# Two graph layers over a dense 8192 x 8192 matrix: opening, change of layers and end rebuilt, features split into two tiles

## What was changed

- The tile `feats` becomes two: `hhi` (`[P, 64, 256]`) and `xw` (`[P, 64, 258]`, xw and the ones). The low part of h goes into `xw`'s memory seen as `[P, 64, 256]`, so every weight tile of layer 2 begins at a multiple of 512 bytes within its tensor; before, consecutive blocks lay 2056 bytes apart.
- Opening: GpSimd adds the two halves of a chunk, and the mean is one matmul of 512 columns instead of two. Four loads of adj go out among the last chunks, and their splits are done during the opening. The loads of x move from the end of the opening into layer 1.
- Change of layers: the low parts of h come back in two loads during layer 1's last group and six in layer 2's first, on two semaphores; the rest of layer 2's accumulators, norms and products moved to other PSUM banks, so that the first two batches need none of the banks of layer 1's last group; the small tensors of the last normalisation are placed in PSUM.
- End: the last batch finishes one half of the features before the other, and evacuation, transposes, additions and stores go by parts.

```diff
-        feats = sb("feats", [P, J, ROW], F32R)
+        hhi = sb("h_high", [P, J, D], F32R)
+        xw = sb("xw_and_ones", [P, J, D + 2], F32R)
...
+        h_rest = xw[:].rearrange("p j e -> p (j e)")[:, 0:J * D].rearrange("p (j d) -> p j d", d=D)
+        halves = hlo[:].bitcast(F32).rearrange("p t d -> p (t d)").rearrange("p (s e) -> p s e", s=2)
...
-        u_ps = ps[:, 0:2, :]
+        def u_ps(k, j):
+            return ps[:, 1, :] if k < INCS else ps[:, 6 + j, :]
         def norm_ps(q):
-            return ps[:, 2 + q, :]
+            return ps[:, q, :]
         def acc2_t(q, f):
-            return ps[:, 4 + 2 * q + f, :]
+            return ps[:, 2 + 2 * q + f, :]
+        h_last = ps[:, 4:6, :].rearrange("p b (t d) -> p (b t) d", d=D)
+        last = {"sums": in_psum(256, (TILES, 3)), "mv": in_psum(272, (TILES, 2)), "rt": in_psum(288, (2, TILES)),
+                "sq": in_psum(304, (2, TILES)), "r0": r0[:], "ra": in_psum(336, (2, TILES)),
+                "rb": in_psum(352, (2, TILES)), "rc": in_psum(368, (2, TILES)), "deg": deg[:],
+                "deg2": ps[:, 1, 400:400 + TILES]}
...
         # sync engine
-            for b in range(PARTS):
-                load_adj(0, b)
-            for i in range(1, G // XTS):
-                for q in range(XTS):
-                    sp.wait_ge(binary_ready, XTS * (i - 1) + q + 1)
-                    load_xt(XTS * i + q, q)
-            for b in range(PARTS, SLOTS):
+            for c in range(XTS, G):
+                sp.wait_ge(binary_ready, c - XTS + 1)
+                load_xt(c, c % XTS)
+                if c >= G - 2 * EARLY and c % 2:
+                    load_adj(0, (c - G + 2 * EARLY) // 2)
+            for b in range(EARLY, SLOTS):
                 load_adj(0, b)
...
         # gpsimd
+            for c in range(G):
+                pool.wait_ge(xt_in[c % XTS], 16 * (c // XTS + 1))
+                if c > 1:
+                    pool.wait_ge(mean_ready, c - 1)
+                nc.gpsimd.tensor_tensor(halves[:, c % 2, :], xt_buf[c % XTS][:, 0:GW], xt_buf[c % XTS][:, GW:2 * GW],
+                                        ALU.add).then_inc(halves_added, 1)
...
         # scalar engine
+            for c in range(G):
+                act.wait_ge(xw_ready, c + 1)
+                nc.scalar.activation(xw[:, c * TILES:(c + 1) * TILES, 0:D],
+                                     xw_banks(c % 2).rearrange("p b (t d) -> p (b t) d", d=D),
+                                     ACT.Copy).then_inc(xw_stored, 1)
+                if c >= G - EARLY - 1 and c < G - 1:
+                    split_hi(0, c - G + EARLY + 1)
...
             def load_h_lo(m):
                 tiles = slice(8 * m, min(8 * m + 8, J - TILES))
                 act.wait_ge(hlo_stored, 16 * min(2 * m + 2, G - 1))
-                if m:
-                    act.wait_ge(hlo_in, 16 * m)
-                act.dma_start(feats[:, tiles, D:2 * D].bitcast(F32), hlo_v[:, tiles, :]).then_inc(hlo_in, 16)
+                act.wait_ge(parts_free, PARTS + K1 - NB + 4 * m + 4)
+                if m > 1:
+                    act.wait_ge(hlo_in[m % 2], 16 * (m // 2))
+                act.dma_start(h_rest[:, tiles, :].bitcast(F32), hlo_v[:, tiles, :]).then_inc(hlo_in[m % 2], 16)
...
-                    if last and b % 4 == 3 and b > 4:
-                        load_h_lo(b // 4 - 1)
+                    if last and b in (20, 28):
+                        load_h_lo((b - 20) // 8)
...
-            load_x(0, 0)
-            act.wait_ge(x_in, 16)
-            load_x(1, 1)
...
                     if first:
-                        if b == 3:
-                            load_h_lo(NB // 4 - 1)
+                        if b % 4 == 2 and b // 4 + 2 < NB // 4:
+                            load_h_lo(b // 4 + 2)
...
+            def evacuate_last():
+                act.wait_ge(half_done, 1)
+                act.wait_ge(turned_back, G - 1)
+                nc.scalar.activation(turned[:, 0, :], acc2_t(1, 0), ACT.Copy).then_inc(turned_in, 1)
+                act.wait_ge(parts_free, PARTS + 2 * K1)
+                nc.scalar.activation(turned[:, 1, :], acc2_t(1, 1), ACT.Copy).then_inc(turned_in, 1)
...
         # tensor engine
             def means(rounds, q):
-                pe.wait_ge(xt_in[q], 16 * rounds)
-                for k in range(KD):
-                    ins = mm(mean_bank(q % 2), avg[:], xt_buf[q][:, k * GW:(k + 1) * GW],
-                             start=k == 0, stop=k == KD - 1)
-                ins.then_inc(mean_ready, 1)
+                c = XTS * (rounds - 1) + q
+                pe.wait_ge(halves_added, c + 1)
+                mm(mean_bank(c % 2), avg[:], halves[:, c % 2, :], start=True, stop=True).then_inc(mean_ready, 1)
...
-            pe.wait_ge(xw_stored, G)
-            pe.wait_ge(binary_ready, G)
+            pe.wait_ge(xw_stored, G - 1)
...
                     for f in range(KD):
-                        for part in range(2):
-                            at = part * D + f * P
-                            mm(acc2_t(q, f), feats[:, JB * b + j, at:at + P],
+                        for part in (hhi, h_rest):
+                            at = f * P
+                            mm(acc2_t(q, f), part[:, JB * b + j, at:at + P],
                                hi[:, b % PARTS, j * GW:(j + 1) * GW],
...
-            pe.wait_ge(acc_free, 2 + G)
             group2(0, 0, first=True)
```

More of the change, by code:

```diff
@@ L37 @@
 XTS = 4
+EARLY = 4
 LN_EPS = 1e-5
@@ L131, in two_layers @@
         acc_free = sem("acc_free")
-        x_in = sem("x_in")
+        x_in = [sem(f"x_in{q}") for q in range(2)]
         x1_ready = sem("x1_ready")
@@ L147, in two_layers @@
         hlo_stored = sem("hlo_stored")
-        hlo_in = sem("hlo_in")
+        hlo_in = [sem(f"hlo_in{q}") for q in range(2)]
         nrow_in = sem("nrow_in")
@@ L165, in acc1, with norm_bank, acc2_banks, final @@
             return ps[:, 4 * q + t, a:b]
-        def norm_bank(q):
-            return ps[:, 4 * q + 2, 0:P]
-        u_ps = ps[:, 0:2, :]
+        def norm_bank(c):
+            if c == G - 1:
+                return ps[:, 1, 0:P]
+            return ps[:, 4 * (c % 2) + 2, 0:P]
+        def u_ps(k, j):
+            return ps[:, 1, :] if k < INCS else ps[:, 6 + j, :]
         def norm_ps(q):
-            return ps[:, 2 + q, :]
+            return ps[:, q, :]
+        def acc2_banks(q):
+            return ps[:, 2 + 2 * q:4 + 2 * q, :]
         def acc2_t(q, f):
-            return ps[:, 4 + 2 * q + f, :]
+            return ps[:, 2 + 2 * q + f, :]
         def acc2(q, t):
-            return ps[:, 4 + 2 * q + t // 2, (t % 2) * D:(t % 2 + 1) * D]
+            return ps[:, 2 + 2 * q + t // 2, (t % 2) * D:(t % 2 + 1) * D]
+        def final(t):
+            return ps[:, (2, 3, 6, 7)[t], 0:D]
+        def in_psum(at, shape):
+            flat = ps[:, 1, at:at + shape[0] * shape[1]]
+            return flat.rearrange("p (a b) -> p a b", a=shape[0])
+        h_last = ps[:, 4:6, :].rearrange("p b (t d) -> p (b t) d", d=D)
[3 more added lines that the diff above has]
+                "deg2": ps[:, 1, 400:400 + TILES]}
+        usual = {"sums": sums[:], "mv": mv[:], "rt": rt[:], "sq": sq[:], "r0": r0[:], "ra": ra[:], "rb": rb[:],
+                 "rc": rc[:], "deg": deg[:], "deg2": deg2[:]}
+        def small(c):
+            return last if c == G - 1 else usual
         def masked_by_act(b):
@@ L259, in _, with split_hi @@
             nc.scalar.activation(sgn_w[:], w_raw, ACT.Sign).then_inc(sign_ready, 1)
[L261 to L268, removed]
+            def split_hi(g, b):
                 act.wait_ge(adj_in[b % SLOTS], landed(g, b))
@@ L271, in split1, with mask @@
                 nc.scalar.activation(hi[:, b % PARTS, :], adj[:, b % SLOTS, :], ACT.Copy).then_inc(hi_ready, 1)
+            def mask(g, b):
+                if g * NB + b >= MASKS:
+                    act.wait_ge(counted, g * NB + b + 1 - MASKS)
+                nc.scalar.activation(masks[:, b % MASKS, :], adj[:, b % SLOTS, :], ACT.Sign
+                                     ).then_inc(act_masked, 1)
+            for c in range(G):
[5 more added lines that the diff above has]
+                    split_hi(0, c - G + EARLY + 1)
+            def split1(g, b):
+                if g or b >= EARLY:
+                    split_hi(g, b)
                 if masked_by_act(b):
[L273 to L276, removed]
+                    mask(g, b)
             def take_roots(c):
                 act.wait_ge(rad_ready, c + 1)
-                nc.scalar.activation(sq[:], rt[:], ACT.Sqrt).then_inc(root_ready, 1)
+                nc.scalar.activation(small(c)["sq"], small(c)["rt"], ACT.Sqrt).then_inc(root_ready, 1)
             def take_h(c, q, t):
                 act.wait_ge(shift_ready, c + 1)
-                nc.scalar.activation(h[:, t, :], xg[:, q, t, :], ACT.Relu, bias=shift[:, t:t + 1],
+                to = h_last[:, t, :] if c == G - 1 else h[:, t, :]
```

(114 more changed lines are left out.)

76 lines of the change are left out of this document (37 added, 39 removed).

## The program it belongs to

```python
def reference(x, adj, w):            # x 8192 x 256, adj 8192 x 8192, w 256 x 256
    h = maximum(layernorm(x), 0)
    xw = (maximum(sign(h), 0)) @ sign(w).T      # 1 where x is above its row's mean
    x = x + relu(adj @ xw)                      # layer 1
    h = maximum(layernorm(x), 0)
    head = (adj > 0) / maximum(sqrt(sum(adj > 0, -1)), 1e-12)
    inc = adj + head
    return x + (inc @ h) / sum(inc, -1)         # layer 2
```

## Where the time went without the edit

| what | before |
|---|---|
| device time, median of 3 (lowest to highest) | 2517.74 us (2514.98 to 2519.15) |
| the profiled execution's own time; its span | 2516.7 us; 2515.0 us |
| busy: TensorE matmul, weight load, VectorE | 2483.3, 2186.1, 2258.6 us |
| busy: ScalarE, GpSimd | 1502.7, 1234.4 us |
| opening: first matmul, first matmul of layer 1 | 5.64 us, 56.34 us |
| last matmul of layer 1 (the counts, L711) | about 1056.2 us |
| start of layer 2's groups 1, 2, 3 | 1156.98, 1247.02, 1337.06 us |
| granted clock 0 to 30, 30 to 60, 90 to 1000, 1000 to 1150 us | 1.00, 0.91, 1.00, 0.95 |
| mean duration on GpSimd of the low part in layer 2 (L253) | 2410 ns |
| mean duration on ScalarE of the high part in layer 2 (L373) | 1062 ns |
| mean duration on VectorE of half an addition to inc (L605) | 684 ns |

### Profiler output for the unedited kernel

One profiled execution on the slowest core, in us unless ns is written; L12 is line 12 of the kernel. 1 busy time (PEld: TensorE's weight loads), 2 busy tenths in 40 slices (PEclk: granted clock), 3 DMA queues, 4 the chain that ended last, 5 costly groups with the idle time before them and its releaser, 6 DMA issues.

```text
span 2515.0 us, 40086 instructions
## 1 busy us (share of the span) xinstructions
PE 2483.3 (99%) x14736; PEld 2186.1 (87%) x14736; DVE 2258.6 (90%) x3648; ACT 1502.7 (60%) x1571; POOL 1234.4 (49%) x524
## 2 busy tenths in 40 slices
PE   8999999999999999899999999999999999999999
PEld 4999999999999999878888888888888888888887
DVE  4899999999999999799899898888898989988996
ACT  4899999999999999634334334334333333333333
POOL 0000000000000000179888888888888888888886
PEclk9999999999999999999999999999999999999999
DMA  7888888888888889956666566566656656656662
GB/s 238 283 289 306 299 299 299 298 297 297 299 297 300 296 301 315 341 182 222 199 197 206 192 208 203 193 212 199 208 198 200 208 187 207 209 193 211 195 201 85
DMA packets 204229, 601.66 MB, mean 239 GB/s; under 512 B 18368, under 2 KB 66816, under 8 KB 204032
## 3 DMA queue, kind: packets, MB, share of 16 engines
q1 hardware_dynamic: 152080, 545.59, 65.1%
q10 hardware_dynamic: 51952, 53.52, 6.6%
HBM read 574.36 MB, written 24.67 MB: 238 GB/s over the span
## 4 chain that ended last, share of the span: by engine, by line
PE 95%; DMA 2%; DVE 1%; issue 1%; ACT 1%; POOL 0%; ACTq 0%; DVEq 0%; SPq 0%
PE ps L748 37%; PE ps L694 19%; PE ps L700 19%; PE ps L754 18%; DMA feats<-hlo_scratch 1%; PE ps L653 1%; PE ps L763 1%; PE ps L663 1%; DVE inc_ring L605 0%; DVE ps L593 0%; ACT hi_ring L271 0%; ACT inc_ring L275 0%; DMA inc_ring<-x_t 0%; DMA x_group<-x 0%; POOL lo_ring L253 0%
## 5 line engine op out<-in xcount | busy, mean ns | idle before, releaser
L253 POOL TENSOR_TENSOR lo_ring<-inc_ring,hi_ring 128x1024 fp32r<-128x1024 f32 x512 | 1233.2, 2410 | 1265.1 <-ACT hi_ring L373 1261.7
L373 ACT ACTIVATE hi_ring<-inc_ring 128x1024 fp32r<-128x1024 f32 x512 | 543.6, 1062 | 877.9 <-PE ps L754 691.9
L748 PE MATMUL ps<-hi_ring,feats 128*128 128x512 f32 x4096 | 1037.6, 395 | 6.5 <-ACT hi_ring L373 5.0
L748 PEld LDWEIGHTS ps<-hi_ring,feats 128*128 128x128 f32 x4096 | 769.3, 188 | 189.4 <-issue 4.1
L605 DVE TENSOR_TENSOR inc_ring<-adj_ring,ps 128x512 f32<-128x512 f32 x1024 | 657.6, 684 | 111.5 <-POOL lo_ring L253 110.5
L456 DVE TENSOR_TENSOR lo_ring<-adj_ring,hi_ring 128x1024 fp32r<-128x1024 f32 x512 | 623.6, 1221 | 70.2 <-ACT hi_ring L271 68.3
L593 DVE SCALAR_TENSOR_TENSOR ps<-adj_ring,ps 128x512 f32<-128x512 f32 x1024 | 659.1, 690 | 0.0
L694 PE MATMUL ps<-feats,hi_ring 128*128 128x258 f32 x4096 | 580.4, 285 | 11.7 <-ACT hi_ring L271 11.7
L271 ACT ACTIVATE hi_ring<-adj_ring 128x1024 fp32r<-128x1024 f32 x512 | 537.6, 1054 | 84.6 <-PE ps L700 60.2
L700 PE MATMUL ps<-feats,lo_ring 128*128 128x258 f32 x4096 | 577.5, 284 | 0.0
L754 PE MATMUL ps<-lo_ring,feats 128*128 128x512 f32 x2048 | 558.6, 395 | 1.2 <-POOL lo_ring L253 1.2
(11 more groups left out here) (52 smaller groups left out, 294.6 us busy)
## 6 DMA issues: line engine op xcount, KB each, us to landing
adj_ring<-adj_packed SPq DMA_DIRECT2D x1024, 512.0 KB, 4.3
x_group<-x ACTq DMA_DIRECT2D x16, 512.0 KB, 7.4
x_scratch<-x_group ACTq DMA_DIRECT2D x16, 512.0 KB, 6.3
x_group<-x_scratch ACTq DMA_DIRECT2D x16, 512.0 KB, 5.0
out<-x_group ACTq DMA_DIRECT2D x16, 512.0 KB, 5.3
hlo_scratch<-h_lo ACTq DMA_DIRECT2D x15, 512.0 KB, 4.9
feats<-hlo_scratch ACTq DMA_DIRECT2D x7, 1024.0 KB, 10.0
inc_ring<-x_t SPq DMA_DIRECT2D x8, 512.0 KB, 3.9
```

Of the source, the lines that this page charges most:

```text
L253: nc.gpsimd.tensor_tensor(lo[:, s, :], inc[:, s % INCS, :], hi[:, s, :].bitcast(F32), ALU.subtract).then_inc(lo_ready, 1)
L373: nc.scalar.activation(hi[:, b % PARTS, :], inc[:, b % INCS, :], ACT.Copy).then_inc(hi_ready, 1)
L748: mm(acc2_t(q, f), feats[:, JB * b + j, at:at + P], hi[:, b % PARTS, j * GW:(j + 1) * GW], start=b == 0 and j == 0 and part == 0, stop=Fal ...
```

## A guess before measuring

TensorE's stream was taken to bound the kernel, apart from three places where it stands still; savings of 14 + 16 + 6 + 2 + 21 = 59 us gave 2459 us, between 2433 and 2485 us 8 times in 10.

## On the chip

Change in run time: -2.5%.

The changed kernel takes 2453.0 us (median of 4 runs, 2452.14 to 2454.66) against 2517.77 us (median of 4, 2514.98 to 2519.15). The ratio is 0.9745, 95% interval 0.9728 to 0.9762: 64.8 us faster. The profiled executions' spans are 2515.0 and 2451.7 us, 63.3 us apart.

A forecast was written before the change was run, and what follows sets the result against it.

The forecast's parts named there:

- Pace of layer 2: Layer 2's batches: aligning every weight tile shortens each batch from a mean of 2.787 us; 21 us taken.
- bound 28: Layer 2: if all the difference is due to the aligned half, a batch takes 2.733 us and 512 save 28 us.
- The averaging down to 21 us: Layer 2's alignment: 28 us if the aligned half explains everything, 14 us if neighbouring tiles share in it; 21 us taken.
- Small operations on VectorE: Start of layer 2: operations of up to 2.29 us stretch it; PSUM and two batches ready early return about 6 us.
- batches ready early: Start of layer 2: two batches ready early, together with small operations in PSUM, return about 6 us.
- The forecast's 47.9 us: Start of layer 2: 13 batches take 47.9 us instead of 36.2, stretched by VectorE's small operations.
- Wait for the low parts: Change of layers: the chain of low-part loads holds ScalarE and so TensorE, then a slow restart follows; worth 16 us.
- the 12.83 us: Change of layers: time for which the chain of low-part loads was said to hold ScalarE, and so TensorE.
- Opening: Before layer 1: halved means and no wait for x start layer 1 near 43 us without slow pieces; 14 us.
- End: End of the kernel: the change there gives 2 us.
- The strongest way to the slower side: Layer 2's VectorE, ScalarE and GpSimd ring slows to 2.91 us a batch: 63 us lost, kernel near 2522 us.

## Afterwards

### Why the prediction was right, and where its terms were off

The prediction was 2459 us (2433 to 2485) and the kernel takes 2453.0. The main cause of the gain is where layer 2's weight tiles begin: with the features split into two tiles and nothing else changed, the kernel before goes from 2516.36 to 2483.03 us, 33.3 of the 64.8 us. With only the start address moved by 8 bytes in the changed kernel, 25 us are lost again; moved by 256 bytes, none. The remaining 8 to 9 us of the layout's gain stay even at 8 bytes, and what brings them was not separated.

**Pace of layer 2 (predicted 21 us, bound 28; measured 33.4).** The mechanism was right: the first batch of each group, with half its tiles aligned, was shorter (2.76 against 2.787 us), and that was read as the effect of the address. The term was sized too small. The bound of 28 us rests on pieces of the chain, which are rounded to 0.01 us: by the starts of the single matmuls that batch takes 2.757 us, which makes the bound 2 x 0.030 x 512 = 31 us. The rest is that its two aligned matmuls on the low part still followed at 229 ns; with all tiles aligned every matmul follows at 227, and a batch takes 2.721 us. The averaging down to 21 us, for neighbours that might share in the gain, had no ground: the neighbour at 8 bytes, on the high part, followed at 231.8 ns, close to the mean of 232.2. Starts of single matmuls, in place of pieces of eight, would have shown both.

**Small operations on VectorE (predicted 6 us with the batches ready early; measured 7.5).** The first group of layer 2 fell from 99.18 to 89.59 us, of which 2.1 are the pace. (The forecast's 47.9 us for its first 13 batches counted from the last matmul of layer 1; from layer 2's first matmul they took 46.2 us, and 37.8 after.) With the small tensors alone put back into SBUF the group took 98.56 us, 9.0 us more. One TENSOR_SCALAR on 8 elements a partition takes 0.17 us in layer 1, while GpSimd is idle, and 2.28 us in layer 2, while GpSimd works on SBUF; with its operands in PSUM it takes 0.17 us there too, though GpSimd is busy for 36.39 of the 40 us from 1060 on. Each of the six long operations, in the kernel before and with the tensors put back, starts while a GpSimd instruction runs and ends 0.02 to 0.03 us after that one ends, so it waits for the end of a whole instruction. The Trainium skill, "SBUF — State Buffer", section "Who interferes with whom", says that an operation of VectorE in a 2-port mode, or with two SBUF inputs against a GpSimd operation that reads SBUF, contends with GpSimd for a port pair that the first to issue holds for its whole instruction. The trace agrees: what was long were TENSOR_SCALAR with one SBUF input and TENSOR_TENSOR or SCALAR_TENSOR_TENSOR with two, up to 2.30 us beside GpSimd's 2.41, and with operands in PSUM none was. That the TENSOR_SCALARs ran in a 2-port mode no row here shows. The batches ready early brought nothing that shows: the first three batches of layer 2 took 9.8 us before (3.48 + 3.52 + 2.78) and 10.4 after (3.42 + 3.54 + 3.43), and with the small tensors put back the group was no shorter than before (98.56 against 99.18 - 2.1 us).

**Wait for the low parts (predicted 16 us; measured 10.5).** The mechanism was right. ScalarE waited in its queue for each load of the low parts to land, and the splits behind it with TensorE. Put back alone in the changed kernel, these waits cost 12 us in the median, and in the profiled execution the last group of layer 1 took 75.1 us instead of 61.5. The step that was off took the 12.83 us that a load had in the chain of waits as time lost and added the restart. A piece of the chain is the time from a cause to its effect. ScalarE did other work in most of it, and then stood still for 4.72 us, as its timeline before shows (start us, duration us; idle time before it in brackets):

```profile
1044.46 2.00 ACT L271 ACTIVATE hi_ring<-adj_ring 128x1024 fp32r<-128x1024 f32 x2 [4.72 <-DMA feats<-hlo_scratch]
```

The waits in the whole last group before (983 to 1057 us; total us, times, longest us):

```profile
ACT hi_ring L271 <- DMA feats<-hlo_scratch: 11.9, 3, 6.3
...
PE ps L694 <- ACT hi_ring L271: 5.8, 2, 3.9
```

So ScalarE's three waits of 11.9 us in all left TensorE idle for 5.8 us, in two waits. The rest is the slower clock after them: the granted clock was 0.89 from 1010 to 1025 us and 0.57 from 1044 to 1052, an estimate of 15 x 0.11 + 8 x 0.43 = 5.1 us. The loss is read from TensorE's batches: the last group took 71.99 us where 61.5 is the rule.

**Opening (predicted 14 us; measured 9.4).** Layer 1 was to begin near 43 us and began at 49.55 in the chain of waits. Its slow pieces went, as forecast: the first two batches of layer 1 took 3.90 us instead of 6.25, at a granted clock of 1.00 where it had been 0.50 from 56.3 to 60.1 us. But the prediction did not follow the new order of work on VectorE. Each of the last comparisons now stands behind a low part, which waits for ScalarE's high part, which waits for the previous chunk's product. With the low parts alone moved behind the last comparison, layer 1 begins at 45.05 us and the kernel takes 2449.26 us. The other 2 us up to there lie in the pace of the chunks: the products follow each other at (39.21 - 11.89) / 12 = 2.28 us, and GpSimd, which adds the halves, waits 17.4 us in 11 waits for loads of x between.

**End (predicted 2 us; measured 1.9).** Evacuation by halves: 0.60 us after the last matmul instead of 1.03, then 0.45 us of transposes instead of 1.11, and the stores begin with the first two tiles.

Measured less predicted, the four terms that missed are off by 12.4, 1.5, -5.5 and -4.6 us and in part cancel: 59 us was forecast, and 63.3 us lie between the two traces, 64.8 between the medians. That the total came so close is in part luck. A rest of 0.9 us lies in layer 1's other batches; it comes with the layout, for that alone brought it too (920.39 us against 921.23). The strongest way to the slower side, a slower ring of VectorE, ScalarE and GpSimd in layer 2, did not come: additions to inc take 685 ns after and 684 before, and TensorE sets the pace at 2.72 us a batch.

### What to carry to other kernels

When matmuls with 4-byte weights run back to back, look at the distance between single starts, sorted by where each weight tile begins: here, with all tiles at a multiple of 256 bytes, a matmul of 512 columns took 227 ns, with all at 8 bytes past one 231, with mixed offsets 232 on average, and changing the layout alone was worth 1.3% of the kernel. Size a wait from the stalled engine's own batches, not from the length of a piece in the chain. Small VectorE operations that run beside GpSimd can wait for the end of its instruction; with their tensors in PSUM they did not, which was worth 9.0 us here. And work that is moved early must not stand in an engine's queue ahead of what the next stage waits for.

### What the runs showed of the hardware

- The weight tile's start address sets how fast matmuls of 512 columns follow: with all tiles at 0 or 256 bytes 227 ns, with all at 8 bytes 231. In the kernel before, where offsets are mixed, the distances on the high part do not fall with the power of two that divides the offset: 234.2 ns at 64 bytes and 234.5 at 128, against 231.8 at 8. The weight load's own record stays at 188 ns, aligned or not; the starts move. The Trainium skill, "SBUF — State Buffer", section "Specifications (TRN2)", gives lines of 16 bytes, with a penalty for each crossing into a new one. By that rule offsets of 16, 32 and 128 bytes should be as fast as 0; the trace differs on the high part, with 232.6, 233.9 and 234.5 ns against 227.0, and the measurement decides. On the low part it differs less: 232.7, 228.0 and 231.0 ns against 229. What in the chip has this period of 256 bytes was not shown.
- Even aligned, a matmul of 512 columns follows the last at 227 ns at a granted clock of 1.00. The Trainium skill, "TensorE: Matmul & The Clock Gate", section "Back-to-back issue gap", gives 518 cycles for 512 columns as the gap of an isolated matmul, an estimate of 216 ns at 2.4 GHz; the trace is 11 ns above it in every aligned batch. No run here isolated these 11 ns.
- In layer 1 the weight tiles come from rings and are aligned in both kernels, while the moving operand begins at many offsets; its matmuls of 258 columns follow at about 120 ns before and after. With the layout alone changed, which takes the distance between the moving blocks from 2056 to 1032 bytes, a group of layer 1 went from 61.69 to 61.63 us. Whether the moving operand's address matters beyond that was not tried.
